# Letting the first batches lead every engine's program, with bias, router and first expert weights in the third step

## The chip, the cores and the metric

One core of one Trainium2 chip runs the whole kernel. The metric is device time in microseconds, the median of several executions. Beside it there is one execution recorded by the hardware profiler, whose trace gives a start and a duration for the instructions of each engine. Engines are TensorE (PE), VectorE (DVE), ScalarE (ACT), GpSimd (POOL) and SyncE (SP, which here only issues transfers).

## The reference, cut to what matters

A gated cross-attention layer is followed by a gated mixture of 16 experts, for 64 batches of 128 tokens and 256 features. What matters here is which inputs each part needs:

```python
q = rope(layernorm(x) @ Wq.T + bq)         # per batch, 16 heads of 16
k = rope(ctx @ Wk.T + bk);  v = ctx @ Wv.T + bv
o = softmax(q @ k.T * 16 ** -0.5) @ v
x = x + tanh(g_xattn) * (o @ Wo.T + bo)
h = layernorm(x)
probs = softmax over tokens of (silu(h @ router_w1) @ router_w2)
pick the 64 best tokens of each expert in each batch, weights normalised
out = x + tanh(g_ffn) * scatter_add(weight * (silu(h @ w1) * (h @ w2)) @ w3)
```

The biases bv and bo, the gates, the router's weights and the expert weights are needed only from the end of the first batch's attention on.

## The kernel before, in words

Each engine has its own program, written out in order; an engine never goes past an instruction that waits. Semaphores join the programs. A value of float32 precision is kept as a sum of two float16 halves, "high" (made by ACT) and "low" (made by DVE or POOL), and a product is three matmuls (`three_pass`).

There are three stretches.

1. An opening, ahead of all loops. SP issues the identity, batch 0 of x, the four attention weights, the rope table, and the small tensors (bq, bk, bv, bo, two gates, router weights, iota and rows; `SMALL_IN` counts eleven transfers on the semaphore `s_small_in`). PE turns the four weights; ACT and DVE split them in halves (`WT4`, `s_wT_hi`, `s_wT_lo`). Then PE, ACT and DVE wait for `s_small_in` and make the tanh of the gates, the halves of the router's weights and `bias_row`, which is bv @ Wo.T + bo. This is a chain that goes PE, ACT, DVE, PE, DVE, ACT, DVE. POOL sets constants and then waits for the scales, which come out of that chain.
2. A loop over steps t = -5 to 15 (`FIRST` to `START`). A step works on several batches at once: it loads x for batch t+6 and ctx for t+4, takes layernorm statistics of x for batch t+5 (`x_stats`, `x_moments` on DVE, `rstd` on POOL), normalises x of t+4 on ACT (`norm_x`), turns x and ctx of t+3 on PE (`turn_x`), splits them (`x_high`, `x_low`), projects q and k of t+3 (`project_qk`, `bias_qk`), rotates those of t+2 on POOL (`rotate_cos`, `rotate_sin`, `rotate_sum`), splits them (`qk_high` on ACT, `qk_low` on POOL), has SP turn them by three transposing transfers (`turn_qk`), and runs the attention of batch t. In t = -5 to -1 most of these find no batch and issue nothing.
3. A loop over 128 expert units, with the remaining attention steps threaded through it.

Three orders matter around the change. On POOL a step is rotate (t+2), then `rstd` for x of t+5, then `qk_low` (t+2). On SP a step is ctx load, x load, then `turn_qk`. The x load of batch n waits until `norm_x` of n-2 is done:

```python
need(sp, s_xn_ready, n - 1)
sp.wait_ge(s_x_in_done, 16 * n)
sp.dma_start(x_in[:, n % 2, :], io["x"][n])
```

QS and KS, the inputs of the transposes, have one buffer each, so `qk_high` of a batch waits until the transposes of the batch before it have landed.

The first weights of experts (512 KB each, three transfers, `load(m, 0)`) are issued by SP in t = -5, and two of them are split by ACT and DVE (`weights(m, 0)`) at the end of t = -2.

Of the kernel before, what the change touches and what calls it, by code (L numbers as in the profile page):

```python
# [9 lines left out]
ALU = mybir.AluOpType  # L10
ACT = mybir.ActivationFunctionType
# [38 lines left out]
def flamingo_kernel(nc, io):  # L50
# [14 lines left out]
    with ctx:  # L65
# [145 lines left out]
        s_w4_in = [sem(f"{w}_in") for w in ("wq", "wk", "wv", "wo")]  # L211
        s_small_in = sem("small_in")
# [112 lines left out]
        SMALL_IN = 16 * 11  # L325
# [34 lines left out]
        def _(sp):  # L360
# [7 lines left out]
            sp.dma_start(rope[:, :, :, :], io["rope"].rearrange("p (c a j) -> p c a j", c=2, a=2)).then_inc(s_small_in, 16)  # L368
            for i, b in enumerate((io["bq"], io["bk"])):
                sp.dma_start(bqk[:, i, :], b.partition_broadcast(P)).then_inc(s_small_in, 16)  # L370
            for i, b in enumerate((io["bv"], io["bo"])):
                sp.dma_start(bvo[:, i, :], b.partition_broadcast(P)).then_inc(s_small_in, 16)
            for i, g in enumerate((io["g_xattn"], io["g_ffn"])):
                sp.dma_start(gates[:, i:i + 1], g.partition_broadcast(P)).then_inc(s_small_in, 16)
            sp.dma_start(rw1_raw[:, :, :], io["rw1"].rearrange("(c p) h -> p c h", p=P)).then_inc(s_small_in, 16)
            sp.dma_start(rw2_raw[:, :], io["rw2"]).then_inc(s_small_in, 16)
            sp.dma_start(iota[:, :], io["iota"]).then_inc(s_small_in, 16)
            sp.dma_start(rows_in[:, :, :], io["rows"].rearrange("p (n c) -> p n c", c=3)).then_inc(s_small_in, 16)
# [80 lines left out]
            for t in range(FIRST, START):  # L459
                load_ctx(t + 4)  # L460
                turn_h(t - 3)
                load_res(t - 1)
                store(t - 2)
                turn_att(t - 1)
                load_x(t + 6)
                turn_qk(t + 2)
                if t == FIRST:
                    for m in range(3):
                        load(m, 0)
                if t == 2:  # L470
                    for m in range(2):
                        keep_split(m, 0)
                        load(m, 1)
# [29 lines left out]
        def _(pool):  # L503
# [10 lines left out]
            pool.wait_ge(s_scales_set, 2)  # L514
            pool.wait_ge(s_small_in, SMALL_IN)
            out_rows = io["out"].rearrange("n s d -> (n s) d")

            def split_weights(g):

                cells = AUX[:, g % 2, :, :, :]  # L520
                w = WT[:, g % 2, :, :]
                left = [w_left[:, k, :].rearrange("p (u b) -> p u b", b=GB) for k in range(2)]
                need(pool, s_sel_ps, 16 * (g - 1))
                pool.tensor_copy(cells[:, :, :, 3:6], rows_in[:, GB * g:GB * (g + 1), :].unsqueeze(1).broadcast_to(
                    [P, E, GB, 3])).then_inc(s_aux_rows, 1)
# [29 lines left out]
            def rotate_cos(n):  # L555
                if has(n):
                    pool.wait_ge(s_qk_sb, n + 1)
                    need(pool, s_rot, n)
# [133 lines left out]
        def _(pe):  # L692
# [9 lines left out]
            pe.wait_ge(s_small_in, SMALL_IN)  # L702
            for k in range(K):
                mm = pe.transpose(T_ps[:, k * P:(k + 1) * P], bvo[:, 0, k * P:(k + 1) * P], ident[:, :])
            mm.then_inc(s_bvT_ps, 1)
            pe.wait_ge(s_wT_lo, 4)
            pe.wait_ge(s_bvT_lo, 1)
            three_pass(pe, vo_bank[:, D:2 * D], lambda a, k: bvT[:, a, k, :],
                       lambda b, k: WT4[:, 3, b, k, :], range(K)).then_inc(s_bias_ps, 1)
            pe.wait_ge(s_rw_lo, 2)  # L710
            pe.wait_ge(s_v_ones, 2)
            pe.wait_ge(s_zero_set, 5)
            pe.wait_ge(s_bias_sb, 1)
# [227 lines left out]
            for t in range(FIRST, START):  # L941
# [22 lines left out]
                project_v(t + 2)  # L964

# [74 lines left out]
        def _(act):  # L1040
# [3 lines left out]
            for w in range(4):  # L1044
                act.wait_ge(s_wT_ps, w + 1)
                high(WT4[:, w, HI, :, :], banks[w][:, :], W_UP).then_inc(s_wT_hi, 1)
            act.wait_ge(s_small_in, SMALL_IN)
            act.activation(tanh_g[:, :], gates[:, :], ACT.Tanh).then_inc(s_tanh_done, 1)
            high(rw1[:, HI, :, :], rw1_raw[:, :, :], W_UP).then_inc(s_rw_hi, 1)
            high(rw2[:, HI, :], rw2_raw[:, :], W_UP).then_inc(s_rw_hi, 1)  # L1050
            act.wait_ge(s_bvT_ps, 1)
            high(bvT[:, HI, :, :], T_ps[:, 0:D], ATT_UP).then_inc(s_bvT_hi, 1)
            act.wait_ge(s_bias_sb, 1)
            high(bias_hi[:, :], bias[:, :], W_UP).then_inc(s_bias_hi, 1)
# [113 lines left out]

            for t in range(FIRST, START):
# [19 lines left out]
                if t == -2:  # L1189
                    for m in range(2):  # L1190
                        weights(m, 0)
# [57 lines left out]
        def _(dve):  # L1249
# [3 lines left out]

            for w in range(4):
                dve.wait_ge(s_wT_hi, w + 1)
                low(WT4[:, w, LO, :, :], banks[w][:, :].rearrange("p (k e) -> p k e", k=K),
                    WT4[:, w, HI, :, :], W_UP).then_inc(s_wT_lo, 1)
            dve.wait_ge(s_rw_hi, 2)
            low(rw1[:, LO, :, :], rw1_raw[:, :, :], rw1[:, HI, :, :], W_UP).then_inc(s_rw_lo, 1)
            low(rw2[:, LO, :], rw2_raw[:, :], rw2[:, HI, :], W_UP).then_inc(s_rw_lo, 1)  # L1260
            dve.wait_ge(s_tanh_done, 1)
            dve.tensor_scalar(x_scale[:, :], tanh_g[:, 0:1], 1.0 / (W_UP * ATT_UP), None,
                              ALU.mult).then_inc(s_scales_set, 1)
            dve.tensor_scalar(w_scale[:, :], tanh_g[:, 1:2], 1.0 / W_UP, None,
                              ALU.mult).then_inc(s_scales_set, 1)
            dve.wait_ge(s_bvT_hi, 1)
            low(bvT[:, LO, :, :], T_ps[:, 0:D].rearrange("p (k q) -> p k q", k=K), bvT[:, HI, :, :],
                ATT_UP).then_inc(s_bvT_lo, 1)
            dve.wait_ge(s_bias_ps, 1)
            dve.scalar_tensor_tensor(out=bias[:, :], in0=vo_bank[:, D:2 * D], scalar=1.0 / (W_UP * ATT_UP),  # L1270
                                     in1=bvo[:, 1, :], op0=ALU.mult, op1=ALU.add).then_inc(s_bias_sb, 1)
            dve.wait_ge(s_bias_hi, 1)
            low(bias_lo[:, :], bias[:, :], bias_hi[:, :], W_UP).then_inc(s_bias_lo, 1)
            dve.wait_ge(s_bias_lo, 1)
            dve.tensor_scalar(bias_row0[:, :], bias_hi[:, :], ident[:, 0:1], None,
                              ALU.mult).then_inc(s_bias_half, 1)
            dve.wait_ge(s_bias_half, 1)
            dve.scalar_tensor_tensor(out=bias_row[:, :], in0=bias_lo[:, :], scalar=ident[:, 1:2],
                                     in1=bias_row0[:, :], op0=ALU.mult, op1=ALU.add).then_inc(s_bias_set, 1)
            dve.wait_ge(s_scales_set, 2)  # L1280
            dve.wait_ge(s_small_in, SMALL_IN)

# [87 lines left out]
            def bias_qk(n):  # L1370
                if has(n):
                    dve.wait_ge(s_qk_ps, n + 1)
                    need(dve, s_rot_sin, n)
# [109 lines left out]

            for t in range(FIRST, START):
# [5 lines left out]
                x_stats(t + 5)  # L1490
                minima(t, 1)
                x_moments(t + 5)
# [25 lines left out]
                if t == -2:  # L1518
                    for m in range(2):
                        weights(m, 0)  # L1520
# [119 lines left out]
```

## Time and profile before

| what | value |
|---|---|
| median of 3 runs | 2756.45 us (2755.3 to 2762.03) |
| the profiled execution | 2751.86 us, of which the span is 2750.1 us |
| PE busy | 2647.4 us, 96% of the span |
| POOL, DVE, ACT busy | 74%, 66%, 57% of the span |
| granted TensorE clock, mean | 0.988 |

The span is the time from the first to the last instruction in the trace; 1.76 us of the profiled execution lie around it. A busy share is a mean over stretches with different limits, so a change to the opening is read from the opening.

### The profile page before, as it was taken

How to read it: one execution, taken by the hardware profiler on the slowest of the kernel's cores; microseconds unless marked ns; L12 is line 12 of the kernel's file. 1: busy time of each engine (PE TensorE's matmuls, PEld its weight loads, DVE VectorE, ACT ScalarE, POOL GpSimd, SP SyncE). 2: the span in 40 equal slices, each digit the busy share in tenths (PEclk: the TensorE clock that was granted, in tenths of full speed). 3: DMA queues.
4: the chain of work that ended last, by engine and by line, in shares of the span. 5: the costliest groups of instructions: out<-in, count | busy, mean ns of one | idle time of the engine just before them, and what ended most of it. 6: DMA issues, size and time to landing. Idle time of an engine off the chain costs nothing. (4 is left out here: it accounts for less than half of the span.)

```text
span 2750.1 us, 62403 instructions
## 1 busy us (share of the span) xinstructions
PE 2647.4 (96%) x21424; PEld 1788.7 (65%) x21424; DVE 1809.1 (66%) x3629; ACT 1559.4 (57%) x3610; POOL 2036.8 (74%) x1994
## 2 busy tenths in 40 slices
PE   5778999999999999999999999999999999999997
PEld 4665666666666666666666666666666666666664
DVE  4787889866676666766666666766667555545543
ACT  4887676665555565565555555555555544444442
POOL 5776887877777777777777777787777676676666
PEclk7999999999999999999999999999999999999999
DMA  5776897866666766765766666676666555555554
GB/s 126 162 143 154 212 221 202 211 143 146 146 143 135 153 148 125 159 142 128 156 141 126 157 142 129 154 141 134 151 135 139 126 133 131 133 133 125 123 125 89
DMA packets 458679, 400.32 MB, mean 146 GB/s; under 512 B 292480, under 2 KB 401024, under 8 KB 458368
## 3 DMA queue, kind: packets, MB, share of 16 engines
q1 hardware_dynamic: 384640, 329.18, 44.1%
q0 software_dynamic: 73728, 67.14, 20.4%
q8 instruction: 176, 2.88, 0.4%
q14 instruction: 135, 1.11, 0.1%
HBM read 228.43 MB, written 100.66 MB: 120 GB/s over the span
## 5 line engine op out<-in xcount | busy, mean ns | idle before, releaser
L45 PE MATMUL bank<-X,W 128*128 128x512 f16 x6144 | 1456.8, 380 | 3.5 <-DVE sg L1481 2.0
L630 POOL TENSOR_TENSOR U<-sg,U 128x512 f16<-128x512 f32 x512 | 615.4, 1202 | 440.9 <-ACT U L1042 440.2
L45 PEld LDWEIGHTS bank<-X,W 128*128 128x128 f16 x6144 | 582.3, 98 | 548.1 <-DVE sg L1481 4.7
L641 POOL DMA_INDIRECT out_dram<-Y,slot_row x512 | 805.2, 1573 | 170.7 <-issue 86.7
L45 PE MATMUL bank<-W,U 128*128 128x256 f16 x6144 | 754.3, 273 | 2.3 <-DVE Y L1459 1.7
L1474 DVE SCALAR_TENSOR_TENSOR sg<-sg,bank 128x512 f32<-128x512 f32 x512 | 351.6, 687 | 507.2 <-ACT sg L1167 506.6
L45 PEld LDWEIGHTS bank<-W,U 128*128 128x128 f16 x6144 | 593.7, 98 | 110.4 <-DVE Y L1459 2.6
L1042 ACT ACTIVATE U<-sg 128x512 f16<-128x512 f32 x512 | 323.1, 631 | 599.8 <-DVE sg L1481 599.3
L1167 ACT ACTIVATE sg<-bank 128x512 f32<-128x512 f32 x512 | 305.1, 596 | 285.7 <-PE bank L45 282.8
L1042 ACT ACTIVATE X<-bank 128x512 f16<-128x512 f32 (+1 forms) x513 | 301.3, 593 | 219.4 <-PE bank L895 215.3
L1459 DVE TENSOR_SCALAR Y<-bank,slots 128x256 f32<-128x256 f32 x512 | 245.9, 480 | 268.2 <-PE bank L45 267.1
L1481 DVE SCALAR_TENSOR_TENSOR sg<-bank,sg 128x512 f32<-128x512 f32 x512 | 350.0, 684 | 17.4
L1078 ACT ACTIVATE Pr<-bank,mn 128x128 f32<-128x128 f32 x1024 | 291.0, 374 | 12.5 <-DVE mn L1293 12.1
L895 PE MATMUL bank<-pick,H 128*128 128x256 f16 x1024 | 195.9, 274 | 6.1 <-DVE pick L1448 5.4
L45 PE MATMUL bank<-WT,xT 128*128 128x256 f16 x1152 | 152.1, 279 | 28.6 <-DVE V L1251 13.8
L1293 DVE TENSOR_REDUCE mn<-bank 128x4 f32<-128x512 f32 x256 | 174.6, 682 | 2.9 <-PE bank L757 2.7
L1300 DVE TENSOR_TENSOR PT<-bank,PT 128x512 f16<-128x512 f32 x256 | 173.7, 678 | 3.7 <-ACT PT L1042 1.9
L768 PE MATMUL bank<-ident,Pr 128*128 128x128 f32 x1024 | 159.7, 280 | 1.0 <-ACT Pr L1078 1.0
L1042 ACT ACTIVATE PT<-bank 128x512 f16<-128x512 f32 x256 | 153.0, 598 | 1.2 <-PE bank L768 1.2
L45 PEld LDWEIGHTS bank<-V,PT 128*128 128x128 f16 x3072 | 111.2, 96 | 60.1 <-DVE PT L1300 25.1
L45 PEld LDWEIGHTS bank<-WT,xT 128*128 128x128 f16 x1152 | 108.8, 99 | 56.7 <-DVE V L1251 15.9
L1448 DVE TENSOR_TENSOR pick<-POS,iota 128x512 f16<-128x512 f16 x128 | 139.4, 1091 | 0.0
(123 smaller groups left out, 2652.3 us busy)
## 6 DMA issues: line engine op xcount, KB each, us to landing
W<-w_split SPq DMA_DIRECT2D x336, 512.0 KB, 6.0
w_raw<-in_w_dram SPq DMA_DIRECT2D x48, 512.0 KB, 5.5
w_split<-W SPq DMA_DIRECT2D x48, 512.0 KB, 3.4
x_in<-in_x_dram SPq DMA_DIRECT2D x64, 128.0 KB, 2.2
c_in<-in_ctx_dram SPq DMA_DIRECT2D x64, 128.0 KB
x_res<-in_x_dram SPq DMA_DIRECT2D x64, 128.0 KB
out_dram<-x SPq DMA_DIRECT2D x64, 128.0 KB, 1.8
out_dram<-Y,slot_row POOLq DMA_INDIRECT x512
```

Source lines behind the costliest of these rows:

```text
L45: mm = eng.matmul(out, stationary(a, k), moving(b, k), start=(first and n == 0), stop=(last and n == len(todo) - 1), skip_group_check=True)
L630: pool.tensor_tensor(U[:, u % 2, LO, f, :], sg[:, f % 2, :], U[:, u % 2, HI, f, :], ALU.subtract).then_inc(s_u_lo, 1)
L641: pool.indirect_dma_start(out=out_rows, out_offset=bass.IndirectOffsetOnAxis(ap=slot_row[:, u % 2, t:t + 1], axis=0), in_=Y[:, t, :], in_o ...
L895: mm = pe.matmul(dst[:, 256 * k:256 * (k + 1)], H[:, n % RING, half, k * P:(k + 1) * P], pick[:, q % 2, b // 2, :, b % 2, :], start=True, ...
L1042: return act.activation(out, in_, ACT.Copy, scale=scale)
L1078: a = act.activation(Pr[:, c % 2, h, :], S_bank(n, c)[:, h * P:(h + 1) * P], ACT.Exp, bias=mn[:, c % 2, h:h + 1], scale=-1.0)
L1167: act.activation(sg[:, f % 2, :], G_ps[:, :], ACT.Tanh, scale=0.5 / W_UP).then_inc(s_th_done, 1)
L1293: dve.tensor_reduce(mn[:, c % 2, :], S_bank(n, c)[:, :].rearrange("p (h k) -> p h k", h=4), AX_X, ALU.min).then_inc(s_min_done, 1)
L1300: dve.tensor_tensor(PT[:, c % 2, LO, :, :], PT_bank(n, c)[:, :].rearrange("p (h q) -> p h q", h=4), PT[:, c % 2, HI, :, :], ALU.subtract). ...
L1459: dve.tensor_scalar(Y[:, t, :], Y_ps[:, 0:D], slots[:, u % 2, t, 0:1], None, ALU.mult).then_inc(s_y_sb, 1)
L1474: dve.scalar_tensor_tensor(out=sg[:, f % 2, :], in0=sg[:, f % 2, :], scalar=1.0, in1=G_ps[:, :], op0=ALU.add, op1=ALU.mult).then_inc(s_gat ...
L1481: dve.scalar_tensor_tensor(out=sg[:, f % 2, :], in0=V_ps[:, :], scalar=0.5 / (W_UP * W_UP), in1=sg[:, f % 2, :], op0=ALU.mult, op1=ALU.mul ...
```

## The change

- SP: right after the attention weights come only rope, bq and bk (three transfers, a new semaphore `s_rope_in`). The other eight small transfers and the three loads of expert weights move from the opening and from step -5 to the start of step -3.
- DVE: `x_stats(0)` and `x_moments(0)` stand in front of the split of the attention weights. The rest of the opening (router, scales, bias chain) moves to the end of step -3, together with `weights(0, 0)` and `weights(1, 0)`, which stood at the end of step -2.
- ACT and PE: the same parts move to the end of step -3. The bias chain uses banks 4 and 5 in place of 7 and 6.
- POOL: no wait for scales and small tensors ahead of its loop. It waits for rope ahead of the first rotation, and for the small tensors in front of `split_weights(0)`.

```diff
 (SP)
             for t in range(FIRST, START):
+                if t == FIRST + 2:
+                    for i, b in enumerate((io["bv"], io["bo"])):
+                        sp.dma_start(bvo[:, i, :], b.partition_broadcast(P)).then_inc(s_small_in, 16)
+                    for i, g in enumerate((io["g_xattn"], io["g_ffn"])):
+                        sp.dma_start(gates[:, i:i + 1], g.partition_broadcast(P)).then_inc(s_small_in, 16)
+                    sp.dma_start(rw1_raw[:, :, :], io["rw1"].rearrange("(c p) h -> p c h", p=P)).then_inc(s_small_in, 16)
+                    sp.dma_start(rw2_raw[:, :], io["rw2"]).then_inc(s_small_in, 16)
+                    sp.dma_start(iota[:, :], io["iota"]).then_inc(s_small_in, 16)
+                    sp.dma_start(rows_in[:, :, :], io["rows"].rearrange("p (n c) -> p n c", c=3)).then_inc(s_small_in, 16)
+                    for m in range(3):
+                        load(m, 0)
                 load_ctx(t + 4)
...
                 turn_qk(t + 2)
-                if t == FIRST:
-                    for m in range(3):
-                        load(m, 0)
 (POOL)
-            pool.wait_ge(s_scales_set, 2)
-            pool.wait_ge(s_small_in, SMALL_IN)
 (PE)
                 project_v(t + 2)
+                if t == FIRST + 2:
+                    pe.wait_ge(s_small_in, SMALL_IN)
+                    for k in range(K):
+                        mm = pe.transpose(banks[4][:, k * P:(k + 1) * P], bvo[:, 0, k * P:(k + 1) * P], ident[:, :])
+                    mm.then_inc(s_bvT_ps, 1)
+                    pe.wait_ge(s_bvT_lo, 1)
+                    three_pass(pe, banks[5][:, 0:D], lambda a, k: bvT[:, a, k, :],
+                               lambda b, k: WT4[:, 3, b, k, :], range(K)).then_inc(s_bias_ps, 1)
+                    pe.wait_ge(s_rw_lo, 2)
+                    pe.wait_ge(s_bias_sb, 1)
 (ACT)
                 p_high(t, 2)
-                if t == -2:
+                if t == FIRST + 2:
+                    act.wait_ge(s_small_in, SMALL_IN)
+                    act.activation(tanh_g[:, :], gates[:, :], ACT.Tanh).then_inc(s_tanh_done, 1)
+                    high(rw1[:, HI, :, :], rw1_raw[:, :, :], W_UP).then_inc(s_rw_hi, 1)
+                    high(rw2[:, HI, :], rw2_raw[:, :], W_UP).then_inc(s_rw_hi, 1)
+                    act.wait_ge(s_bvT_ps, 1)
+                    high(bvT[:, HI, :, :], banks[4][:, 0:D], ATT_UP).then_inc(s_bvT_hi, 1)
+                    act.wait_ge(s_bias_sb, 1)
+                    high(bias_hi[:, :], bias[:, :], W_UP).then_inc(s_bias_hi, 1)
                     for m in range(2):
                         weights(m, 0)
 (DVE)
+            x_stats(0)
+            x_moments(0)
+            for w in range(4):
+                dve.wait_ge(s_wT_hi, w + 1)
+                low(WT4[:, w, LO, :, :], banks[w][:, :].rearrange("p (k e) -> p k e", k=K),
+                    WT4[:, w, HI, :, :], W_UP).then_inc(s_wT_lo, 1)
...
                 norm_h(t - 2)
-                if t == -2:
+                if t == FIRST + 2:
+                    dve.wait_ge(s_rw_hi, 2)
+                    low(rw1[:, LO, :, :], rw1_raw[:, :, :], rw1[:, HI, :, :], W_UP).then_inc(s_rw_lo, 1)
+                    low(rw2[:, LO, :], rw2_raw[:, :], rw2[:, HI, :], W_UP).then_inc(s_rw_lo, 1)
...
+                    low(bvT[:, LO, :, :], banks[4][:, 0:D].rearrange("p (k q) -> p k q", k=K), bvT[:, HI, :, :],
+                        ATT_UP).then_inc(s_bvT_lo, 1)
...
+                    low(bias_lo[:, :], bias[:, :], bias_hi[:, :], W_UP).then_inc(s_bias_lo, 1)
...
                     for m in range(2):
                         weights(m, 0)
```

## Rows read from the trace of the kernel before

**Rows 1.** Busy time by stretch: from:to, length, each engine's busy time (instructions), granted clock, DMA.

```profile
43.00:235.00 192.00, 145.16 (x1862) 123.83 (x1859) 155.21 (x363) 158.40 (x477) 141.42 (x220) 0.92 0.70 144
235.00:2750.00 2515.00, 2486.83 (x19487) 1653.90 (x19487) 1638.87 (x3236) 1388.38 (x3111) 1876.13 (x1738) 1.00 0.65 146
```

**Rows 2.** Timeline, 0 to 75 us, SP: first transpose of `turn_qk`; start, duration, instruction.

```profile
36.22 1.35 SPq L454 DMA_TRANSPOSE QT<-QS  x1
...
44.96 2.17 SPq L454 DMA_TRANSPOSE QT<-QS  x1
...
54.46 1.24 SPq L454 DMA_TRANSPOSE QT<-QS  x1
```

**Rows 3.** Same timeline: what stands between two turns; in brackets idle time and its end.

```profile
42.31 0.63 ACT L1042 ACTIVATE QS<-rot_a 128x512 f16<-128x512 f32 x1 [4.62 <-DMA KT<-KS]
...
43.63 0.67 POOL L622 TENSOR_TENSOR QS<-rot_a,QS 128x256 f16<-128x256 f32 x1 [0.42 <-ACT KS L1042]
...
51.82 0.63 ACT L1042 ACTIVATE QS<-rot_a 128x512 f16<-128x512 f32 x1 [0.33 <-DMA KT<-KS]
```

**Rows 4.** Same timeline: the opening, from the small transfers to the first normalised batch.

```profile
5.11 0.43 SPq L372 DMA_DIRECT2D X<-in_bv_dram  x1
...
8.47 0.43 SPq L378 DMA_DIRECT2D rows_in<-in_rows_dram  x1
...
8.78 0.60 ACT L1042 ACTIVATE WT<-bank 128x512 f16<-128x512 f32 x1 [0.21 <-PE bank L699]
...
14.45 0.20 ACT L1048 ACTIVATE tanh_g<-gates 128x2 f32<-128x2 f32 x1 [5.07 <-DMA rows_in<-in_rows_dram]
...
15.10 0.43 DVE L1251 SCALAR_TENSOR_TENSOR rw<-X,rw 128x256 f16<-128x256 f32 x1 [4.99 <-ACT rw L1042]
...
19.78 0.42 DVE L1315 BATCH_NORM_STATS2 ln_st<-x_in 128x6 f32<-128x256 f32 x1
...
21.97 0.60 ACT L1106 ACTIVATE xn<-x_in,ln_shift,ln_rs 128x256 f32<-128x256 f32 x1 [3.41 <-POOL ln_shift L615]
```

**Rows 5.** Same timeline: batch 0 from statistics and projection to rotation.

```profile
24.67 0.43 DVE L1315 BATCH_NORM_STATS2 ln_st<-x_in 128x6 f32<-128x256 f32 x1 [2.66 <-DMA x_in<-in_x_dram]
...
26.02 2.74 PE L45 MATMUL bank<-WT,xT 128*128 128x256 f16 x12 [2.11 <-DVE xT L1326]
...
26.38 0.26 POOL L615 TENSOR_SCALAR ln_shift<-ln_mv,ln_rs 128x1 f32<-128x1 f32 x1
...
28.79 0.69 DVE L1374 SCALAR_TENSOR_TENSOR qk<-bank,bqk 128x512 f32<-128x512 f32 x1 [2.83 <-PE bank L45]
...
29.57 1.26 POOL L561 TENSOR_TENSOR rot_a<-qk,rope 128x512 f32<-128x512 f32 x1 [2.92 <-DVE qk L1374]
...
30.80 1.40 POOL L568 TENSOR_TENSOR rot_b<-qk,rope 128x256 f32<-128x256 f32 x2
```

**Rows 6.** Same timeline: the first expert weights on ACT and DVE, beside POOL.

```profile
34.72 1.99 ACT L1042 ACTIVATE W<-w_raw 128x1024 f16<-128x1024 f32 x2
...
35.80 3.68 DVE L1251 SCALAR_TENSOR_TENSOR W<-w_raw,W 128x1024 f16<-128x1024 f32 x2 [2.77 <-ACT W L1042]
...
36.36 2.03 POOL L561 TENSOR_TENSOR rot_a<-qk,rope 128x512 f32<-128x512 f32 x1 [0.17 <-POOL KS L624]
...
38.36 2.37 POOL L568 TENSOR_TENSOR rot_b<-qk,rope 128x256 f32<-128x256 f32 x2
```

**Rows 7.** Tile W, whole span, DVE's splits: duration in ns, min/median/max.

```profile
L1251 DVE SCALAR_TENSOR_TENSOR W<-w_raw,W x48: 1207/1256/4154, 35.8 to 556.0; 128x1024 f16<-128x1024 f32 x48
```

**Rows 8.** DMA issues, 0 to 60 us: median us from issue to landing, last column.

```profile
w_raw<-in_w_dram SPq DMA_DIRECT2D x3, 512.0 KB, 7.6
x_in<-in_x_dram SPq DMA_DIRECT2D x7, 128.0 KB, 2.1
...
gates<-in_g_xattn_dram SPq DMA_DIRECT2D x1, 0.5 KB, 6.1
```

**Rows 9.** DMA traffic, 8 to 14 us, in 40 equal slices of 0.15 us.

```profile
GB/s 212 164 137 137 171 123 96 62 82 89 14 0 0 62 14 0 0 0 0 0 0 0 0 0 0 0 0 7 24 45 117 193 260 313 247 312 365 378 376 418
```

More of the change, by code:

```diff
@@ L211, in flamingo_kernel @@
         s_w4_in = [sem(f"{w}_in") for w in ("wq", "wk", "wv", "wo")]
+        s_rope_in = sem("rope_in")
         s_small_in = sem("small_in")
@@ L324, in flamingo_kernel @@
         w_again = [[sem(f"w{i + 1}_again{k}") for k in range(2)] for i in range(3)]
-        SMALL_IN = 16 * 11
+        ROPE_IN, SMALL_IN = 16 * 3, 16 * 8
         def has(n):
@@ L367, in _ @@
                 sp.dma_start(w_raw[:, i, :, :], w.rearrange("(c p) d -> p c d", p=P)).then_inc(s_w4_in[i], 16)
-            sp.dma_start(rope[:, :, :, :], io["rope"].rearrange("p (c a j) -> p c a j", c=2, a=2)).then_inc(s_small_in, 16)
+            sp.dma_start(rope[:, :, :, :], io["rope"].rearrange("p (c a j) -> p c a j", c=2, a=2)).then_inc(s_rope_in, 16)
             for i, b in enumerate((io["bq"], io["bk"])):
[L370 to L378, printed above, removed]
+                sp.dma_start(bqk[:, i, :], b.partition_broadcast(P)).then_inc(s_rope_in, 16)
             def load(m, e):
@@ L523, in split_weights @@
                 need(pool, s_sel_ps, 16 * (g - 1))
+                if g == 0:
+                    pool.wait_ge(s_small_in, SMALL_IN)
                 pool.tensor_copy(cells[:, :, :, 3:6], rows_in[:, GB * g:GB * (g + 1), :].unsqueeze(1).broadcast_to(
@@ L557, in rotate_cos @@
                     pool.wait_ge(s_qk_sb, n + 1)
+                    if n == 0:
+                        pool.wait_ge(s_rope_in, ROPE_IN)
                     need(pool, s_rot, n)
@@ L701, in _ @@
                 mm.then_inc(s_wT_ps, 1)
[L702 to L710, printed above, removed]
             pe.wait_ge(s_v_ones, 2)
             pe.wait_ge(s_zero_set, 5)
-            pe.wait_ge(s_bias_sb, 1)
+            pe.wait_ge(s_wT_lo, 4)
             def m_free(t, use):
@@ L1042, in high @@
                 return act.activation(out, in_, ACT.Copy, scale=scale)
[L1044 to L1054, printed above, removed]
             act.wait_ge(s_zero_set, 5)
@@ L1167, in gate_tanh @@
                 act.activation(sg[:, f % 2, :], G_ps[:, :], ACT.Tanh, scale=0.5 / W_UP).then_inc(s_th_done, 1)
+            for w in range(4):
+                act.wait_ge(s_wT_ps, w + 1)
+                high(WT4[:, w, HI, :, :], banks[w][:, :], W_UP).then_inc(s_wT_hi, 1)
             for t in range(FIRST, START):
@@ L1252, in low @@
                                                 op0=ALU.mult, op1=ALU.subtract)
[L1254 to L1281, printed above, removed]
             def weights(m, u):
@@ L1372, in bias_qk @@
                     dve.wait_ge(s_qk_ps, n + 1)
+                    if n == 0:
+                        dve.wait_ge(s_rope_in, ROPE_IN)
                     need(dve, s_rot_sin, n)
@@ L1482, in gated @@
                                          in1=sg[:, f % 2, :], op0=ALU.mult, op1=ALU.mult).then_inc(s_u_done, 1)
+            x_stats(0)
+            x_moments(0)
+            for w in range(4):
+                dve.wait_ge(s_wT_hi, w + 1)
+                low(WT4[:, w, LO, :, :], banks[w][:, :].rearrange("p (k e) -> p k e", k=K),
+                    WT4[:, w, HI, :, :], W_UP).then_inc(s_wT_lo, 1)
             for t in range(FIRST, START):
@@ L1489, in _ @@
                 route_gate(t - 4)
-                x_stats(t + 5)
+                if t > FIRST:
+                    x_stats(t + 5)
                 minima(t, 1)
-                x_moments(t + 5)
+                if t > FIRST:
+                    x_moments(t + 5)
                 p_low(t - 1, 3)
@@ L1517, in _ @@
                 norm_h(t - 2)
-                if t == -2:
+                if t == FIRST + 2:
+                    dve.wait_ge(s_rw_hi, 2)
+                    low(rw1[:, LO, :, :], rw1_raw[:, :, :], rw1[:, HI, :, :], W_UP).then_inc(s_rw_lo, 1)
+                    low(rw2[:, LO, :], rw2_raw[:, :], rw2[:, HI, :], W_UP).then_inc(s_rw_lo, 1)
+                    dve.wait_ge(s_tanh_done, 1)
+                    dve.tensor_scalar(x_scale[:, :], tanh_g[:, 0:1], 1.0 / (W_UP * ATT_UP), None,
+                                      ALU.mult).then_inc(s_scales_set, 1)
+                    dve.tensor_scalar(w_scale[:, :], tanh_g[:, 1:2], 1.0 / W_UP, None,
+                                      ALU.mult).then_inc(s_scales_set, 1)
+                    dve.wait_ge(s_bvT_hi, 1)
+                    low(bvT[:, LO, :, :], banks[4][:, 0:D].rearrange("p (k q) -> p k q", k=K), bvT[:, HI, :, :],
+                        ATT_UP).then_inc(s_bvT_lo, 1)
+                    dve.wait_ge(s_bias_ps, 1)
+                    dve.scalar_tensor_tensor(out=bias[:, :], in0=banks[5][:, 0:D], scalar=1.0 / (W_UP * ATT_UP),
+                                             in1=bvo[:, 1, :], op0=ALU.mult, op1=ALU.add).then_inc(s_bias_sb, 1)
+                    dve.wait_ge(s_bias_hi, 1)
+                    low(bias_lo[:, :], bias[:, :], bias_hi[:, :], W_UP).then_inc(s_bias_lo, 1)
+                    dve.wait_ge(s_bias_lo, 1)
+                    dve.tensor_scalar(bias_row0[:, :], bias_hi[:, :], ident[:, 0:1], None,
+                                      ALU.mult).then_inc(s_bias_half, 1)
+                    dve.wait_ge(s_bias_half, 1)
+                    dve.scalar_tensor_tensor(out=bias_row[:, :], in0=bias_lo[:, :], scalar=ident[:, 1:2],
+                                             in1=bias_row0[:, :], op0=ALU.mult, op1=ALU.add).then_inc(s_bias_set, 1)
+                    dve.wait_ge(s_scales_set, 2)
+                    dve.wait_ge(s_small_in, SMALL_IN)
                     for m in range(2):
```

## The prediction, made blind

> **What bounds the kernel now.** I read the busy time by stretch first. From 235 us on, PE is busy 2486.83 of 2515 us; from 43 to 235 us it is busy 145 of 192, and ACT, with 158, is the fullest engine [rows 1]. The change touches nothing behind step -1, so it can only move the moment at which the middle stretch starts; PE's 2515 us follow it unshortened.
>
> So the second view was the timeline of the first 60 us, and the question what sets the pace there. The first transposes of `turn_qk` start at 36.22, 44.96 and 54.46 [rows 2]. Between two of them stands a closed ring: the transposes land, ACT's `qk_high`, which had been idle for 4.62 us until that landing, starts at 42.31, `qk_low` runs on POOL from 43.63, and the next turn is issued at 44.96 [rows 2, 3]. 42.31 - 36.22 = 6.1 us of transposing and 44.96 - 42.31 = 2.65 us of splitting make 8.74; the next round, 9.5, again has ACT waiting for the landing, if only for 0.33 us [rows 3]. From 36.22 on the ring turns by itself, so the gain of the change is 36.22 less the time at which the first `turn_qk` starts after it. Call that T.
>
> **The change part by part.** *What leaves the front.* Before, ACT is done with the attention weights at 8.78 + 0.60 = 9.38, and then everything waits for the last small transfer, which lands at 14.45. The bias chain follows, and only at 19.78 does DVE take the statistics of x[0], so that the first `norm_x` starts at 21.97 [rows 4]. After the change the statistics stand ahead of all that: x loads land in 2.1 us [rows 8], and statistics and shift take about 2 us, as 24.67 to 26.64 for another batch [rows 5]. They are ready near 6, with nothing but setup beside them on DVE and POOL, and `norm_x(0)` starts when ACT is free, at 9.4. That is 12.57 earlier. Everything from there to the first projection keeps its distances: x[2] is loaded at 10.0 in place of 22.57, the projection starts at 26.02 - 12.57 = 13.45, `bias_qk(0)` at 16.2, the rotation at 17.0 [rows 5]. If nothing were put in behind it, `turn_qk(0)` would come 12.57 earlier too.
>
> *What goes in at step -3.* Three engines now meet the small tensors, the bias chain and the expert weights in the middle of the pipeline's filling, and `qk_low(0)` is behind them: POOL's order is rotate (batch 0), `rstd` for x[3], `qk_low(0)`; x[3]'s statistics are DVE's first work in step -2; and DVE reaches step -2 only after the bias chain and two weight splits. T is therefore a sum along DVE.
>
> 1. The small transfers. SP issues them after x[2], from 10.4 on. Eight take 0.48 us each (5.11 to 8.47 for seven spacings [rows 4]), so rows_in is issued at 13.8. Bounds of its landing: 13.8 + 2.1 = 15.9, as an unqueued load, and 13.8 + 5.98 = 19.8, as rows_in itself took (8.47 to 14.45 [rows 4, 8]). Between them: the traffic falls to nothing from 10.2 to 12.05, while the gates (issued at 6.06, landing at 12.16) are the next in line, and rows_in lands 2.3 behind them [rows 4, 8, 9]. I take this empty 1.85 us as the gates' own and keep it. The bytes of bo, issued at 10.9, should be through at about 12.5; 12.5 + 1.85 + 2.3 = 16.7. PE reaches its wait at 16.2, when the first projection is done, so a landing before that gives nothing.
> 2. The bias chain: 14.45 to 19.78 before, 5.33 us [rows 4].
> 3. A collision that the trace of before has in another place. DVE's split of the router weights reads two operands in SBUF, and now runs while POOL rotates batch 0 (17.0 to 20.2 and beyond). Where such an operation meets the rotation before, the two seem to take turns in whole instructions: DVE's two W splits take 3.68 in place of 2 x 1.21, POOL's first product 2.03 in place of 1.26, and the two next 2.37 in place of 1.40 [rows 5 to 7]; each loses about the length of what the other had begun. So the split of rw1, ready 0.65 behind the landing, at 17.35, waits for the end of the first product at 18.26 (+0.9), and that of rw2 waits for one half of the second, 0.7. With the small gaps I take 1.7. Bounds: 0 (both fall into gaps) and 2.4 (each meets a whole 1.26). The same price makes the landing almost indifferent between 16.3 and 17.6: the split waits for the same product.
> 4. Two weight splits at 1.21, 2.42 together [rows 7]; POOL is then idle. The weights' own landing is covered: issued at 14.3 and 14.8, with the median of 7.6 us [rows 8] they land at 21.9 and 22.4, while DVE leaves the bias chain at 16.7 + 5.33 + 1.7 = 23.7 and needs ACT's half of the first then, 1.0 us of work. If they came later than 22.7, each us would go onto T.
> 5. Statistics of x[3] to POOL's shift, 24.67 to 26.64, 1.97 [rows 5]; then `qk_low` up to the turn, 43.63 to 44.96, 1.33 [rows 2, 3]. ACT's `qk_high(0)` is covered: even if its two weight halves (1.99 [rows 6]) began only at the end of the bias chain, they would end at 25.7; two operations of 0.6 and `qk_high` (1.3, from 42.31 to 43.63 [rows 3]) make 28.2, and `qk_low` starts at 29.45 - 1.33 = 28.1; as ACT's last part of the chain ends before DVE's, it is done earlier than that.
>
> T = 16.7 + 5.33 + 1.7 + 2.42 + 1.97 + 1.33 = 29.45. The gain is 36.22 - 29.45 = 6.8 us.
>
> The Trainium skill (SBUF — State Buffer, Who interferes with whom) states that a VectorE instruction with two SBUF inputs and a GpSimd instruction that reads SBUF exclude each other for the whole instruction; by that rule the third term is the 1.7 to 2 us taken, without it T would be 27.75 and the gain 8.5, and the trace agrees by its 3.68 us [rows 6].
>
> *What moves with it.* The weight splits no longer stand in step -2, where they lay beside the rotation of batch 1; that had cover in the ring (a landing at 42.3), so it gains nothing. In the new order the projections of batches 1 and 2 are late against the ring: statistics at 26.15, projection of batch 1 at 27.5, 2.74 us at the lower clock level [rows 5], then v, the turn of x[2], its split and the next 2.74, so that the first scores come near 37.1, 1.5 behind the landing at 35.55. A round later ACT had only 0.33 to spare before [rows 3], so up to 0.8 may be lost, nothing if PE's clock is at its upper level there. I take 0.4, which leaves **6.4 us**. The profiled execution would be 2751.86 - 6.4 = 2745.5; it lies 4.6 below the median of the runs, and for the median I say 2756.45 - 6.4 = **2750.0**.
>
> With all bounds: the best is a chain from 16.2 without collision, T = 27.25, a gain of 9.0; the worst a landing at 19.8 with half a us of collision and 0.8 lost behind, a gain near 4.
>
> **The rivals.** *No collision and early transfers*, a gain of 8.5 to 9: 2747.5 to 2748. For it speaks that splits also ran at 1.21 [rows 7], against it that both engines are due in the same 3 us. Chance 0.2.
>
> *The opening is swallowed later*, a gain of 0 to 3, 2753.5 to 2756.5: ACT, with 158 of 192 us, could be the true bound of the middle stretch, and a softmax chain that starts late against the ring would take back what the ring won. For it the 0.33 us [rows 3], against it the 4.62 us one round earlier. Chance 0.17.
>
> *Slower*: x[3]'s load is now issued behind eight small and three weight transfers, and POOL's `rstd` for x[3] stands in front of `qk_low(0)`. Each us that x[3] lands after 26.15 goes onto T. It decides at 33 (no gain) and at 41 (0.3% slower). Issued at about 17, it has 9 us where weights took 7.6 [rows 8]; at twice that it costs 6 us and the time is as before. Chance of any time slower by over 0.3%: 0.05; of this rival in all 0.08.
>
> **How the numbers follow.** The forecast has the remaining 0.55. 0.3% of this kernel, 8.3 us, is about what a measurement can tell from no change. The forecast's own 4.2 to 7.4 lie inside that; its upper edge with the runs' spread, and rather more than half of the first rival, lie beyond it: faster 0.25, same 0.70, slower 0.05. The range 2745 to 2755 holds gains of 1.5 to 11.5: all bounds, and some us for the median, since three runs spread over 6.7.
>
> **What would show it.** Right: `norm_x(0)` at 9.4, the projection at 13.4, the tanh of the gates at 16 to 17.5, DVE's split of rw1 longer than its 0.43 [rows 4] or late, the first statistics of step -2 at 26, `turn_qk` at 29.5 and 38.2. Wrong: a tanh at 19 or later, W splits waiting for their weights, `rstd` for x[3] waiting for a load, or rounds of the ring longer than 8.74 and 9.5.

## The result, and the profile after

The changed kernel takes 2750.3 us (median of 11 runs, 2748.56 to 2751.48), the kernel before 2755.94 us (median of 11, 2753.12 to 2762.03). The ratio is 0.9976, with a 95% interval of 0.9968 to 0.9984: 5.6 us, or 0.24%, is gone, and the interval lies below 1. The profiled execution after the change takes 2750.3 us (span 2748.5), that of before had taken 2751.86. This one pair differs by 1.6 us only; where the rest of the gain is in it is the subject of the first two experiments.

The timeline of the first 50 us after the change; columns as in [rows 2 to 6].

```profile
6.27 1.28 ACT L1046 ACT_TABLE_LOAD   x1 [6.27 <-PE bank L702]
...
9.48 0.62 ACT L1099 ACTIVATE xn<-x_in,ln_shift,ln_rs 128x256 f32<-128x256 f32 x1
...
13.49 2.74 PE L45 MATMUL bank<-WT,xT 128*128 128x256 f16 x12 [1.52 <-DVE xT L1302]
...
13.86 0.43 SPq L461 DMA_DIRECT2D rows_in<-in_rows_dram  x1
...
17.05 1.26 POOL L564 TENSOR_TENSOR rot_a<-qk,rope 128x512 f32<-128x512 f32 x1 [2.52 <-DVE qk L1352]
17.67 0.20 ACT L1188 ACTIVATE tanh_g<-gates 128x2 f32<-128x2 f32 x1 [4.47 <-DMA rows_in<-in_rows_dram]
...
18.28 1.57 POOL L571 TENSOR_TENSOR rot_b<-qk,rope 128x256 f32<-128x256 f32 x2
18.32 0.95 DVE L1256 SCALAR_TENSOR_TENSOR rw<-X,rw 128x256 f16<-128x256 f32 x1 [1.36 <-ACT rw L1046]
...
19.19 0.69 DVE L1256 SCALAR_TENSOR_TENSOR rw<-rw_raw,rw 128x16 f16<-128x16 f32 x1
...
23.98 2.35 DVE L1256 SCALAR_TENSOR_TENSOR W<-w_raw,W 128x1024 f16<-128x1024 f32 x2
...
26.25 0.42 DVE L1291 BATCH_NORM_STATS2 ln_st<-x_in 128x6 f32<-128x256 f32 x1
...
28.18 0.67 POOL L625 TENSOR_TENSOR QS<-rot_a,QS 128x256 f16<-128x256 f32 x1
...
29.50 1.35 SPq L447 DMA_TRANSPOSE QT<-QS  x1
...
33.48 1.48 PE L45 MATMUL bank<-WT,xT 128*128 128x256 f16 x12 [1.42 <-DVE xT L1302]
...
34.80 0.39 PE L751 MATMUL bank<-KT,QT 128*128 128x128 f16 x4
...
35.55 0.63 ACT L1046 ACTIVATE QS<-rot_a 128x512 f16<-128x512 f32 x1 [2.37 <-DMA KT<-KS]
...
38.20 1.24 SPq L447 DMA_TRANSPOSE QT<-QS  x1
```

Beside the rows of before: the first normalised batch starts at 9.48 in place of 21.97 [rows 4], the first projection at 13.49 in place of 26.02 [rows 5], and 12.5 us are won there. The small tensors then land at 17.67 in place of 14.45 [rows 4], and DVE's row of work behind them holds the first `turn_qk` until 29.50, 6.72 us earlier than before [rows 2]. The next follows 8.70 later, as the 8.74 of before.

DMA traffic after the change, 8 to 20 us, in 40 equal slices of 0.3 us:

```profile
GB/s 147 157 82 51 0 0 0 0 0 0 34 290 212 82 147 181 184 116 41 18 7 0 0 0 24 70 183 236 288 317 392 396 410 417 382 389 410 406 362 393
```

A pause like that of before [rows 9] stands here from 14.3 to 15.2 us.

Busy time of the two long stretches after the change, columns as in [rows 1]: PE's share of the last one is what it was.

```profile
43.00:235.00 192.00, 143.18 (x1822) 122.37 (x1820) 150.00 (x354) 154.79 (x463) 135.95 (x213) 0.91 0.69 141
235.00:2748.00 2513.00, 2486.49 (x19485) 1655.56 (x19485) 1637.79 (x3236) 1387.23 (x3109) 1875.99 (x1738) 1.00 0.67 146
```

### The profile page after: what moved, and what is told of

Read it like the earlier page. It is cut to its first block and busy times, and to the rows that moved or that the text cites. A ratio compares the mean times of both kernels' runs of the same rounds, so it can differ in the third digit from the quotient of the medians.

```text
span 2748.5 us, 62403 instructions
## 1 busy us (share of the span) xinstructions
PE 2651.5 (96%) x21424; PEld 1794.3 (65%) x21424; DVE 1807.5 (66%) x3629; ACT 1559.5 (57%) x3610; POOL 2035.0 (74%) x1994
```

## Experiments

The measure of each is the time of the first `turn_qk`, called T, and the stretch to the eighteenth, the last before the loop over units is in full swing. The landing of the small tensors is read from ACT's tanh, which waits for it; in the last kernel ACT comes later, and it is read from the transfer of rows_in. The traces gave:

| kernel | small tensors landed | T | stretch to the 18th | 18th | that execution |
|---|---|---|---|---|---|
| before, first profile | 14.45 | 36.22 | 191.68 | 227.90 | 2751.86 |
| before, again | 15.28 | 36.92 | 194.12 | 231.04 | 2756.53 |
| changed, first profile | 17.67 | 29.50 | 197.06 | 226.56 | 2750.3 |
| changed, again | 17.70 | 29.25 | 194.02 | 223.27 | 2747.08 |
| statistics lead alone | 15.89 | 34.25 | 192.73 | 226.98 | 2751.62 |
| weight splits back | 17.89 | 27.34 | 197.92 | 225.26 | 2750.29 |
| router splits later | 17.71 | 28.46 | 196.03 | 224.49 | 2749.5 |
| gates first | 15.69 | 27.92 | 194.12 | 222.04 | 2744.45 |
| extra matmuls | 17.98 | 29.59 | 195.84 | 225.43 | 2748.88 |
| chain one step later | 20.4 | 23.78 | 195.90 | 219.68 | 2744.24 |

### Both kernels profiled again

Neither is edited.

> The kernel before, profiled again. What is asked: the profiled executions of before and after are 1.56 us apart while the medians are 5.64 apart, and the first turn_qk is 6.72 earlier. Theory A (the middle stretch, from the first to the eighteenth turn_qk, varies by some us from execution to execution with TensorE's granted clock, and the profile of before was a short one): the first turn_qk again within 0.2 us of 36.22, but the stretch from the first to the eighteenth turn_qk not again 191.68; I expect 192 to 198 and a time of 2753 to 2758. Theory B (the change itself lengthens the middle stretch by about 5 us): 191.7 within 1 us here.

> The changed kernel, profiled again. Theory A: the first turn_qk within 0.2 us of 29.50, the stretch from the first to the eighteenth turn_qk anywhere between 191 and 198 (197.06 in its first profile). Theory B: 197 within 1 us again.

Busy time from the first to the eighteenth `turn_qk`, columns as in [rows 1]. The kernel before, first profile:

```profile
36.22:227.90 191.68, 141.46 (x1841) 123.33 (x1841) 156.18 (x364) 154.53 (x468) 142.26 (x219) 0.91 0.70 145
```

The kernel before, profiled again:

```profile
36.92:231.04 194.12, 145.54 (x1841) 126.33 (x1841) 155.29 (x364) 154.91 (x468) 142.08 (x219) 0.89 0.68 143
```

The changed kernel, first profile:

```profile
29.50:226.56 197.06, 146.85 (x1855) 127.75 (x1853) 153.86 (x363) 154.50 (x467) 140.44 (x219) 0.90 0.69 141
```

The changed kernel, profiled again:

```profile
29.25:223.27 194.02, 145.06 (x1855) 126.32 (x1853) 153.07 (x363) 154.71 (x467) 140.32 (x219) 0.91 0.68 143
```

The second column is the length. The four lengths go with PE's busy time (141.46, 145.06, 145.54, 146.85), while ACT's is the same in all (154.5 to 154.9); the rows alone leave open whether PE sets the length.

What was measured: T came back within 0.7 and 0.25 us, where 0.2 was expected, and the stretch did not: 194.12 where it had been 191.68, and 194.02 where it had been 197.06. The second pair is 7.7 us apart at the eighteenth turn and 9.45 us in time. Theory B, 5 us by the change itself, falls, and theory A holds so far as the length varies: the 1.6 us between the two first profiles is a short middle stretch of before against a long one of after. A smaller lengthening by the change is not excluded by two profiles of each (means 192.9 and 195.5). The 0.7 us in T goes with the landing of the small tensors, 14.45 and 15.28, whose transfers are the same.

### The statistics lead alone

The kernel before with one part of the change:

```diff
 (DVE)
+            x_stats(0)
+            x_moments(0)
             for w in range(4):
                 dve.wait_ge(s_wT_hi, w + 1)
...
-                x_stats(t + 5)
+                if t > FIRST:
+                    x_stats(t + 5)
...
 (POOL)
-            pool.wait_ge(s_scales_set, 2)
-            pool.wait_ge(s_small_in, SMALL_IN)
...
+                    if n == 0:
+                        pool.wait_ge(s_small_in, SMALL_IN)
```

> The kernel before with one part of the change alone: the statistics of x[0] in front of DVE's program and POOL free to make the shift at once; transfers, bias chain and weights stay where they were, ahead of the loop. Theory (what held norm_x(0) is then ACT's last part of the bias chain, at 18.56): norm_x(0) at 18.6 in place of 21.97 and the first turn_qk near 32.9, about half of the change's gain. Rival (the first batch was held by the transfers of x and ctx behind the small ones): turn_qk later than 34.

Timeline of this kernel:

```profile
15.89 0.20 ACT L1048 ACTIVATE tanh_g<-gates 128x2 f32<-128x2 f32 x1 [6.33 <-DMA rows_in<-in_rows_dram]
...
19.90 0.58 ACT L1106 ACTIVATE xn<-x_in,ln_shift,ln_rs 128x256 f32<-128x256 f32 x1
...
34.25 1.35 SPq L454 DMA_TRANSPOSE QT<-QS  x1
```

T is 34.25 and not 32.9, but the small tensors landed 1.44 later here than in the first profile of before. From the landing on, the distances are those expected: `norm_x(0)` 4.0 behind it (7.5 before [rows 4]), T 18.4 behind it (21.8 before [rows 2, 4]). So this part alone is worth 3.4 us at an equal landing (2.0 and 2.7 as T stands against the two profiles of before). The sign written down for the rival, a turn later than 34, is met in its number, but not its cause: TensorE turns x[0] at 20.74, 0.26 behind the end of `norm_x(0)`, where before it was 0.25. The rest of the 6.7 to 7.7 falls, by difference, to the step that the small tensors moved; no run has that alone.

### The weight splits back at the end of step -2

```diff
 (ACT and DVE, end of step)
+                if t == FIRST + 3:
                     for m in range(2):
                         weights(m, 0)
```

> The changed kernel with the split of the two first expert weights back at the end of step -2, where it stood before; their loads stay where the change put them. Theory (turn_qk(0) is a sum along DVE, of which the two splits are 2.3 us): the first turn_qk at 27.2, as the statistics of x[3] follow the bias chain at 24.0. Rival (ACT's queue sets it: qk_high(0) ends at 26.76 in the changed kernel, and ACT still has the bias chain in front): no earlier than 28.1 or so, or unchanged at 29.5.

Timeline of this kernel:

```profile
23.78 0.42 DVE L1292 BATCH_NORM_STATS2 ln_st<-x_in 128x6 f32<-128x256 f32 x1
...
27.34 1.35 SPq L447 DMA_TRANSPOSE QT<-QS  x1
...
28.50 3.42 DVE L1257 SCALAR_TENSOR_TENSOR W<-w_raw,W 128x1024 f16<-128x1024 f32 x2
```

T is 27.34 where 27.2 was expected, 2.2 and 1.9 us below the two profiles of the changed kernel: the statistics of x[3] follow the bias chain directly. So the sum of the changed kernel runs along DVE, and ACT's queue was not what set its T. (Without the splits ACT is close behind: POOL's `rstd` for x[3] then waits until 24.88 for ACT's `norm_x`, some 0.3 us.) But the splits now lie beside POOL's rotation of batch 1, take 3.42 us, and the next round takes 9.85 in place of 8.7: half of it is given back at once, and no single time shows the rest.

### The router splits behind the split of bvT

```diff
+                    dve.wait_ge(s_bvT_hi, 1)
+                    low(bvT[:, LO, :, :], banks[4][:, 0:D]..., bvT[:, HI, :, :], ATT_UP).then_inc(s_bvT_lo, 1)
                     dve.wait_ge(s_rw_hi, 2)
                     low(rw1[:, LO, :, :], rw1_raw[:, :, :], rw1[:, HI, :, :], W_UP).then_inc(s_rw_lo, 1)
...
-                    dve.wait_ge(s_bvT_hi, 1)
-                    low(bvT[:, LO, :, :], ...
```

> The changed kernel with DVE's split of the router's weights and the two scales moved behind its split of bvT, so that the split of bvT (one operand in PSUM) does not wait behind operations that meet POOL's rotation. Theory (the collision costs the chain 1.0 us): the first turn_qk at 28.5, the two router splits still longer than 0.43 and 0.17 us, but beside TensorE's three-pass product. Rival (the 1.0 us comes from the longer wait for the small transfers or from ACT): 29.5 unchanged.

Timeline of this kernel:

```profile
19.22 0.41 DVE L1256 SCALAR_TENSOR_TENSOR rw<-X,rw 128x256 f16<-128x256 f32 x1
...
19.36 1.39 POOL L580 TENSOR_TENSOR rot_a<-rot_a,rot_b 128x512 f32<-128x512 f32 x1
...
19.55 1.24 DVE L1256 SCALAR_TENSOR_TENSOR rw<-rw_raw,rw 128x16 f16<-128x16 f32 x1
...
28.46 1.35 SPq L447 DMA_TRANSPOSE QT<-QS  x1
```

The landing is the same (17.71) and T falls from 29.50 and 29.25 to 28.46, as expected. The collision is still there: a split of 16 columns that takes 0.17 us by itself takes 1.24, since POOL's sum has just begun. It now stands where DVE would have waited for TensorE anyway.

### The gates first

```diff
 (SP, among the small transfers of step -3)
-                    for i, g in enumerate((io["g_xattn"], io["g_ffn"])):
-                        sp.dma_start(gates[:, i:i + 1], g.partition_broadcast(P)).then_inc(s_small_in, 16)
...
 (SP, step -4, behind the load of ctx[0])
+                if t == FIRST + 1:
+                    for i, g in enumerate((io["g_xattn"], io["g_ffn"])):
+                        sp.dma_start(gates[:, i:i + 1], g.partition_broadcast(P)).then_inc(s_small_in, 16)
```

> The changed kernel with the two transfers of the gates issued in step -4, right behind the load of ctx[0], while SP waits for the first normalised batch anyway; the other small transfers stay in step -3. Theory (the 1.6 to 1.9 us in which the DMA queues are empty belong to the gates, and the last small transfer lands that much later for it): the tanh of the gates at 15.5 to 16.3 in place of 17.67, the first turn_qk at 28.0 to 28.6. Rival (the empty stretch belongs to any small transfers after a pause, or the two gates now delay x[2]): tanh at 17 or later and turn_qk at 29.5, or a first projection later than 13.49.

Timeline of this kernel:

```profile
12.76 0.43 SPq L459 DMA_DIRECT2D rows_in<-in_rows_dram  x1
...
15.69 0.20 ACT L1189 ACTIVATE tanh_g<-gates 128x2 f32<-128x2 f32 x1 [2.84 <-DMA rows_in<-in_rows_dram]
...
16.13 0.69 DVE L1353 SCALAR_TENSOR_TENSOR qk<-bank,bqk 128x512 f32<-128x512 f32 x1 [2.84 <-PE bank L45]
...
17.07 1.23 DVE L1257 SCALAR_TENSOR_TENSOR rw<-rw_raw,rw 128x16 f16<-128x16 f32 x1
...
27.92 1.35 SPq L447 DMA_TRANSPOSE QT<-QS  x1
```

Its DMA traffic, 0 to 24 us, in 40 equal slices of 0.6 us:

```profile
GB/s 0 0 5 149 241 198 314 329 248 350 285 248 239 125 144 120 13 1 152 155 151 220 216 165 89 129 283 406 376 341 386 386 370 306 34 0 36 183 0 0
```

rows_in lands 2.9 us behind its issue where it took 3.8 in the changed kernel; with the 1.1 by which it is issued earlier that makes the 2.0 us of the landing. The pause in the traffic has moved with the gates, to about 10 to 10.8 us, and none is left from 14 to 16. T comes 1.3 to 1.6 us earlier, at 27.92, just below the 28.0 to 28.6 expected. The rest is not collected: DVE has `bias_qk(0)`, behind the first projection, until 16.8, and the split of 16 columns then meets POOL's first product and takes 1.23. Its single time, 2744.45, is the lowest of the single ones, but its stretch (194.12) is a short one too.

### What the middle stretch gives back

The rounds of `turn_qk` from the third on (us):

| kernel | 3rd to 4th | 4th to 5th | first five rounds |
|---|---|---|---|
| before, two profiles | 9.85, 11.35 | 11.50, 11.53 | 52.82, 55.26 |
| changed, two profiles | 10.95, 11.05 | 13.02, 12.92 | 56.02, 55.79 |
| extra matmuls | 10.02 | 11.52 | 53.98 |

The longer rounds are those in which the granted clock falls. The kernel with extra matmuls asks whether the clock is the cause:

```diff
                 route_1(t - 3)
+                if 0 <= t <= 4:
+                    for _ in range(16):
+                        pe.matmul(banks[2][:, 384:512], sixteen[:, :], sixteen[:, :], start=True, stop=True,
+                                  skip_group_check=True)
                 project_v(t + 2)
```

> The changed kernel with 16 extra matmuls of 128 columns, whose result nothing reads, in front of project_v at the end of steps 0 to 4, where TensorE waits 2 to 3 us for DVE's split of v. Nothing of the computation changes. Theory (what the opening wins is given back in part in rounds 2 to 5 of turn_qk, since the granted clock falls to half for 2 to 4 us there, as it did not in the first profile of before): in rounds in which the clock now stays at 1.00, the round from the third to the fourth turn_qk takes 9.85 in place of 10.95 to 11.05, that from the fourth to the fifth 11.5 in place of 12.9 to 13.0; the first five rounds together 53.5 in place of 55.8 to 56.0, the median 1 to 3 us below 2750.3. Rival (the rounds are longer for another reason, the order of transfers or ACT's chain, and the clock only shows TensorE's waiting): rounds unchanged whatever the clock does, or the clock still falls.

Busy time of stretches of 2 us in the changed kernel, three in the round from the third `turn_qk` and one in the next; columns as in [rows 1], the granted clock third from the end:

```profile
46.00:48.00 2.00, 0.10 (x1) 0.10 (x2) 0.52 (x2) 1.87 (x7) 1.67 (x3) 1.00 0.01 4
48.00:50.00 2.00, 2.00 (x20) 1.88 (x20) 1.53 (x3) 1.37 (x5) 2.00 (x3) 0.65 0.78 110
50.00:52.00 2.00, 2.00 (x22) 1.94 (x19) 1.42 (x4) 0.95 (x3) 1.52 (x2) 0.50 1.06 214
...
60.00:62.00 2.00, 2.00 (x24) 1.94 (x22) 0.69 (x2) 1.16 (x4) 1.92 (x3) 0.50 1.04 195
```

The same stretches in the kernel with extra matmuls:

```profile
46.00:48.00 2.00, 0.76 (x14) 0.58 (x11) 0.29 (x1) 2.00 (x8) 1.38 (x3) 1.00 0.03 8
48.00:50.00 2.00, 1.81 (x28) 1.71 (x28) 1.94 (x5) 1.24 (x6) 2.00 (x3) 1.00 0.83 71
50.00:52.00 2.00, 1.61 (x24) 1.33 (x23) 1.92 (x5) 2.00 (x7) 1.81 (x2) 1.00 1.02 213
...
60.00:62.00 2.00, 1.94 (x29) 1.71 (x29) 2.00 (x5) 1.90 (x6) 1.83 (x2) 1.00 0.94 182
```

And one stretch of the round from the third turn in the kernel before, first and second profile:

```profile
56.00:58.00 2.00, 1.94 (x35) 1.76 (x33) 1.94 (x6) 1.90 (x7) 1.92 (x3) 1.00 1.22 198
```

```profile
56.00:58.00 2.00, 1.95 (x10) 1.64 (x11) 1.52 (x3) 1.16 (x5) 2.00 (x3) 0.51 0.68 82
```

In the changed kernel TensorE works 0.10 of the 2 us in front of 48, and then the clock falls from 2.4 to 1.2 GHz for some 3 us. With the extra matmuls it works 0.76 and the clock stays. In the next round, from 60 to 62 us, it is 0.50 against 1.00. The rounds are then 10.02 and 11.52, as long as where before had no fall: the falls cost 1.0 and 1.5 us in these rounds. The kernel before shows the same without an edit: the round from its third turn took 9.85 at a clock of 1.00 and 11.35 with a fall in it. So far the theory. Its end was missed: the median is 2749.83 (ratio to before 0.9979, interval 0.997 to 0.9988). By the medians that is 0.5 below the changed kernel and not 1 to 3, and the ratio, 0.9979 against 0.9976, has it no faster: the runs show no difference. In its profile later rounds were longer: 15.37 from the sixth to the seventh turn, where the changed kernel had 13.83 and 13.77. A fall of the clock stands there in both, but a longer one here: the clock is at 0.50 from 78.5 to 88.7 us, in the changed kernel from 82.7 to 89.5. Whether that makes the 15.37 was not tried. What the clock takes at two places of the middle stretch is thus shown, what it takes over all of it is not.

### A version that follows from the sum

The small tensors and expert weights are issued behind the loads of ctx[1] and x[3]; the bias chain stands at the end of step -2, with the router's splits behind the split of bvT; the two weight splits stand at the ends of steps -1 and 0.

```diff
 (SP: the block of eight small loads and three weight loads)
-                if t == FIRST + 2:      (at the start of the step)
+                if t == FIRST + 2:      (behind load_x(t + 6))
 (PE, ACT, DVE: the bias chain)
-                if t == FIRST + 2:
+                if t == FIRST + 3:
...
-                    for m in range(2):
-                        weights(m, 0)
+                if FIRST + 4 <= t < FIRST + 6:
+                    weights(t - FIRST - 4, 0)
```

> A version that follows from the sum: the small transfers and the expert weights are issued behind the loads of ctx[1] and x[3], the bias chain stands at the end of step -2 in place of step -3, the router's split behind the split of bvT, and the two weight splits at the end of steps -1 and 0. Theory (nothing then stands between the first projection at 13.5 and turn_qk(0)): the first turn_qk at 23.8, a gain of 12.4 at this place; the bias chain then stands before the first scores, which come 1.5 to 2.7 us behind the landing of the transposes, so that 9 to 12 us reach the end: ratio to the kernel before 0.9957 to 0.9967. Rival (the middle stretch is bound by ACT and swallows what the opening wins): a ratio of 0.9975 or more, not below that of the change.

Timeline of this kernel:

```profile
22.28 0.19 ACT L1188 ACTIVATE tanh_g<-gates 128x2 f32<-128x2 f32 x1
...
23.78 1.35 SPq L447 DMA_TRANSPOSE QT<-QS  x1
...
26.98 1.17 DVE L1523 TENSOR_SCALAR X<-X,ident 128x256 f16<-128x256 f16 x1
...
32.46 0.63 PE L751 MATMUL bank<-KT,QT 128*128 128x128 f16 x4
```

T is 23.78, as expected, and the first scores come 2.7 us behind the landing of the transposes, which shows as 29.78 in ACT's start. The median is 2744.24 (5 runs), the ratio to before 0.9957, interval 0.9944 to 0.9971: 12.0 us. The interval overlaps that of the change (0.9968 to 0.9984) by 0.0003, but the single times do not meet: 2743.33 to 2746.63 here, 2748.56 to 2751.48 there, 2747.08 in its second profile. T is 12.4 and 13.1 us earlier than in the two profiles of before, so the opening's gain reaches the end nearly whole. The version moves several things at once; the kernels above price two of them alone, the weight splits and the router's splits.

Two edits more on top, the gates in step -4 and the router's splits behind the whole chain, and then the extra matmuls again:

> The version with the chain at the end of step -2, and two edits more: the gates issued in step -4, and the router's splits and scales behind the whole bias chain, so that nothing of the chain waits behind them. Theory: the first turn_qk stays at 23.8; the bias chain is some 1 us shorter, so the second and third turn_qk come up to 1 us earlier against the first (10.53 down to 9.5 to 10); median 2742.5 to 2744, 0 to 1.5 below the version without these edits. Rival (the second round is held by the first weight split on ACT or by the late first scores alone): no difference.

> The same with the 16 extra matmuls of the warm kernel in steps 0 to 4. Theory (a fallen clock lengthens rounds 1 to 5): the first five rounds 54 to 55 in place of about 56.5, median 2741 to 2743. Rival (rounds are longer for another reason): equal to the version without.

One stretch of the round from the third turn, without and with the extra matmuls:

```profile
50.00:52.00 2.00, 2.00 (x14) 1.63 (x13) 1.71 (x3) 1.94 (x8) 0.41 (x1) 0.50 0.14 47
```

```profile
50.00:52.00 2.00, 2.00 (x31) 1.86 (x29) 1.42 (x3) 1.95 (x7) 0.65 (x2) 1.00 0.10 30
```

They bring nothing that shows, as both rivals had it: 2745.52 (ratio 0.9961, 0.9947 to 0.9974) and 2746.86 (0.9965, 0.9952 to 0.9979). T stayed at 23.88 and 23.69, but the second round was 11.11 and 11.08, not shorter than the 10.53 without the edits, and the first five rounds 56.73 and 56.78. Without the extra matmuls the clock fell in the third round (11.36) and the fifth (14.08); with them it stayed at 1.00 from 36 to 74 us, and these rounds took 11.37 and 14.16. So in this order something other than the clock sets them. What it is was not tried.

## Why the prediction was right, and where not

The time came out at 2750.3 against 2750.0, and T at 29.50 against 29.45. That the two T agree to 0.05 us is partly luck, as two terms missed in opposite ways. So is the 0.3 of the time: the gain came out at 5.6 for 6.4, and the median of before, now of 11 runs, 0.5 lower.

- *The ring.* In both kernels ACT waits for the transposes in the first two rounds. From the third on the rounds took 9.85 to 14.41 in the first profile of before, and what sets those is not shown. That a gain of T still passes through nearly whole is shown by the version that follows from the sum (12.4 to 13.1 in T, 12.0 in time).
- *What leaves the front.* As said: `norm_x(0)` at 9.48 (9.4), projection at 13.49 (13.45), rotation at 17.05 (17.0).
- *The landing of the small tensors*, the first term, was 1.0 us too short: 17.67 against 16.7. That a pause returns and belongs to the gates was right (shown by the kernel with gates first). Its parts missed in opposite ways: the traffic ahead of it ran until 14.3 and not 12.5, the pause took 0.9 and not 1.85, and from its end to the landing it was 2.5 for 2.3. The bytes ahead of the gates are the mis-sized part.
- *The collision*, the third term, was 0.7 too long: the bias chain took 23.98 - 17.67 = 6.31, 0.98 above its 5.33, and not 1.7. With the later landing the split of rw1 met half of POOL's second product and not the whole first one: 0.95 in place of 0.43. Both splits still waited, and the router-splits kernel shows the 0.8 to 1.0 us as theirs.
- *The weight splits, the statistics, the way to the turn*: 2.27 for 2.42, 1.93 for 1.97 up to `qk_low`, 1.32 for 1.33. That the two splits are a term of T is shown by the kernel with splits back.
- *What moves with it* failed as a step. I gave 0.4 us away for first scores at 37.1, 1.5 behind the landing. They came at 34.80. The second of the two projections priced at 2.74 began at 33.48 and took 1.48. (Before, the same twelve matmuls took 2.74 at 26.02 and 1.47 at 49.98, at a granted clock of 0.50 and 1.00. In the changed profile the granted clock reads 1.00 beside both projections, though the first, at 27.59, took 2.74; so this record does not tell why they differ.) And the landing I compared with is that of all three transposes, for which ACT's `qk_high` waited until 35.55; by the program the first scores wait only for Q and the first half of K. What the middle stretch gave back in place of the 0.4 is not settled: mean T of the two profiles each is 36.57 and 29.38, 7.2 apart, and the medians are 5.6 apart, which leaves 1.6 us, but the interval of the ratio allows a gain of 4.4 to 8.8, and 7.2 lies in it. If it is real, it lies in the first five rounds, longer by 1.9 in the mean of two profiles each. Falls of the clock in rounds three and four of the changed kernel are shown to cost 1.0 and 1.5 there. In the kernel before the long fall stands earlier, at 0.50 from 39 to 49 us in both profiles, in the first two rounds; the first takes 8.74 all the same, as the 8.70 of the changed kernel at 1.00. Why the falls come where they do in either order stays open.
- *The rivals.* Collision and landing both cost what a rival had denied. The swallowed opening had 0 to 3 us of gain, and the interval begins at 4.4; at most the open 1.6 us are of its kind. The late x[3] had no part: it landed at 22.4, and DVE came at 26.25.
- The Trainium skill (SBUF — State Buffer, Who interferes with whom) states the exclusion for two SBUF inputs and for the two-port modes of copies and `tensor_scalar`. The trace agrees on both: 1.24 us for the split of 16 columns, and in the version with the later chain 1.17 us for the `tensor_scalar` of float16 that takes 0.29 alone.

## What to carry to other kernels

When a chain is moved out of the front of a pipeline, look for the first ring of waits that turns by itself and sum what now stands in front of its first turn, along the one engine whose program order holds it; here moving work behind that turn, and not just later, is what paid (12.0 us against 5.6). A single pair of profiles can hide such a gain: read the place of the edit in two profiles of each kernel, and take the end from medians.

## What the runs showed that was not expected

- ScalarE's table load moved. Before, it stood at 0.72 us, beside the first transfers; after the change it starts at 6.27, behind the wait for the first turned weights, and its 1.28 us are in the way of the first split. The splits caught up, as the weights came one by one: ACT was done at 9.62 in place of 9.38.
- The landing of the small transfers varies by 1.4 us among three profiles of one order on SP (14.45, 15.28 and, with the statistics lead, 15.89), but only by 0.3 among five of the changed order (17.67 to 17.98).
- A split of 16 columns beside a long operation of POOL took about as long as that operation (1.23 to 1.24 us for 0.17).
